# Bias addition on VectorE, one group of value matmuls a trip in the first attention, and another order of query blocks in the second

**Profiler page.** The page is one execution under the profiler, slowest core; times in us unless marked ns, Lnnn a source line. Parts: engine busy times, 40 slices in busy tenths (PEclk is TensorE's granted clock), DMA queues, the critical chain, the costliest instruction groups (busy, mean ns, idle before and its releaser), DMA issues. The chain is left out here.

```text
span 3902.2 us, 57439 instructions
## 1 busy us (share of the span) xinstructions
PE 3479.9 (89%) x22104; PEld 1277.1 (33%) x22104; DVE 2189.5 (56%) x4288; ACT 2973.3 (76%) x3008; POOL 247.5 (6%) x193
## 2 busy tenths in 40 slices
PE   7599999999999999999992997799998999996297
PEld 4222223222222322322241553323222322234154
DVE  8777767766776776777666325324325124246642
ACT  4599999999999999999950114599898998992011
POOL 0200000000000000000000341200000000000143
PEclk9799999999999999999995998899999999998599
DMA  7700003000120003000021336711213022002143
GB/s 229 205 11 7 12 12 61 12 12 12 34 39 12 11 8 66 12 7 9 4 86 42 87 87 220 199 24 31 50 26 69 7 45 50 12 15 92 42 108 67
DMA packets 138763, 207.96 MB, mean 53 GB/s; under 512 B 19184, under 2 KB 85360, under 8 KB 136304
## 3 DMA queue, kind: packets, MB, share of 16 engines
q1 hardware_dynamic: 126192, 187.40, 17.6%
q0 software_dynamic: 12288, 16.79, 2.5%
HBM read 118.91 MB, written 76.55 MB: 50 GB/s over the span
## 5 line engine op out<-in xcount | busy, mean ns | idle before, releaser
L958 ACT ACTIVATE a_probs<-a_scores 128x1024 f32<-128x1024 f32 (+1 forms) x1764 | 1785.1, 1167 | 53.0 <-PE a_scores L930 51.5
L903 PE MATMUL a_sums<-a_probs,a_values 128*32 128x512 f32 x7760 | 1095.9, 607 | 8.8 <-DVE a_out_sb L996 5.5
L958 ACT ACTIVATE b_probs<-b_scores 128x1024 f32<-128x1024 f32 x912 | 968.8, 1286 | 55.7 <-DVE b_scores L1066 35.5
L930 PE MATMUL a_scores<-a_q_split,a_k_split 50*128 50x512 f32 x4096 | 848.7, 457 | 37.1 <-DMA a_q_split<-shift 25.3
L930 PEld LDWEIGHTS a_scores<-a_q_split,a_k_split 50*128 50x128 f32 x4096 | 381.9, 185 | 962.6 <-ACT a_probs L958 786.5
L903 PE MATMUL b_sums<-b_probs,b_values 128*32 128x512 f32 (+3 forms) x4608 | 573.7, 575 | 16.7 <-DVE b_out_sb L996 15.5
L930 PE MATMUL b_scores<-b_q_split,b_k_split 50*128 50x512 f32 (+3 forms) x2304 | 460.4, 441 | 73.3 <-ACT b_probs L958 53.8
L1066 DVE TENSOR_TENSOR b_scores<-b_scores,b_band 128x256 f32<-128x256 f32 (+2 forms) x560 | 182.6, 398 | 611.3 <-PE b_scores L930 611.1
L1044 DVE SCALAR_TENSOR_TENSOR a_powers<-a_powers,a_logs 128x512 f32<-128x512 f32 x648 | 450.6, 695 | 4.1
L930 PEld LDWEIGHTS b_scores<-b_q_split,b_k_split 50*128 50x128 f32 x2304 | 211.8, 187 | 550.5 <-ACT b_probs L958 469.2
L1026 DVE TENSOR_SCALAR a_logs<-a_scores 128x512 f32<-128x512 f32 x216 | 148.3, 687 | 247.8 <-PE a_scores L930 247.8
(11 more groups left out here) (336 smaller groups left out, 2507.0 us busy)
## 6 DMA issues: line engine op xcount, KB each, us to landing
qk_parts<-a_num SPq DMA_DIRECT2D x64, 256.0 KB, 4.0
qk_parts<-b_num SPq DMA_DIRECT2D x64, 256.0 KB, 3.4
a_k_split<-qk_parts SPq DMA_DIRECT2D x96, 128.0 KB, 4.4
a_w<-in_w SPq DMA_DIRECT2D x24, 512.0 KB, 5.3
b_k_split<-qk_parts SPq DMA_DIRECT2D x96, 128.0 KB, 4.4
b_w<-in_w SPq DMA_DIRECT2D x24, 512.0 KB, 5.0
values<-a_v SPq DMA_DIRECT2D x8, 1024.0 KB, 5.7
a_values<-values SPq DMA_DIRECT2D x16, 512.0 KB, 5.8
```

The lines of the kernel that those rows point to most:

```text
L903: last = nc.tensor.matmul(sums[h * 2 * HD:(h + 1) * 2 * HD, lo:lo + w], values[:, k, h * 2 * HD:(h + 1) * 2 * HD], source[:, at:at + w], s ...
L930: last = nc.tensor.matmul(scores[t % DEPTH][:, at:at + w], k_split[k // KEYS][head_rows(h, ROWS), h // 2, k % KEYS * P:(k % KEYS + 1) * P] ...
L958: nc.scalar.activation(probs[t % ring][:, 0:n * QW], scores[t % DEPTH][:, 0:n * QW], ACT.Exp, scale=1.0 if causal else 1 / LOG2E).then_inc ...
```

**Old kernel.**

| | us |
|---|---|
| median of three runs (range) | 3905.73 (3904.13 to 3908.03) |
| the profiled execution, its span | 3903.95, 3902.2 |
| PE busy in the span | 3479.9 (89%) |
| ACT busy | 2973.3 (76%) |
| DVE busy | 2189.5 (56%) |
| POOL busy | 247.5 (6%) |
| first attention, first to last exponential (start) | 151.1 to 1986.4 |
| second attention | 2499.7 to 3523.2 |

**Reference program.**

```python
# x: [1, 4096, 256] f32; 16 heads of 16
x = x + attn_a(layernorm(x))    # rope on q and k, all keys:  softmax(q k^T / 4) v @ Wu.T + bu
x = x + ffn(layernorm(x))       # 8 experts, 512 tokens each, silu(x W1) * (x W3) @ W2
x = x + attn_b(layernorm(x))    # qkv with bias, relative-position bias, causal: softmax(q k^T / 4 + bias) v @ Wout + bout
x = x + ffn(layernorm(x))
```

**Modification.**

1. The eight additions of bias to X leave GpSimd's program. DVE does them, each behind one of the eight divisions of head group 1.
2. In the first attention a tile is put in a trip of its own: where two tiles would be added in the same trip, the later one moves to the next.
3. The second attention takes the blocks in the order 7, 6, 0, 5, 1, 4, 2, 3. The four trips of two banks in place of three (short cycles) stand at the end of a head group and are no longer spread. The output stage after it follows the same order, and the queries of step 2 are loaded after all the key chunks.

```diff
+STEP_ORDER = (7, 6, 0, 5, 1, 4, 2, 3)
...
-        q = QC - 1 - s if causal else s
+        q = blocks[s]
...
-    short = {(i + 1) * cycles // narrow - 1 for i in range(narrow)}
+    short = set(range(cycles - narrow, cycles)) if causal else {(i + 1) * cycles // narrow - 1 for i in range(narrow)}
...
     tile_trip = [max(aside[b][1] if b in aside else trip_of[b] for b, _ in x[2]) for x in tiles]
     assert tile_trip == sorted(tile_trip)
+    if not causal:
+        for i in range(1, TILES):
+            tile_trip[i] = min(max(tile_trip[i], tile_trip[i - 1] + 1), T - 1)
...
-                    if i == 1:
-                        load_block(2)
+            load_block(2)
             load_block(3)
...
-            pool.wait_ge(weights, 48)
-            for c in range(QC):
-                if c >= 1:
-                    pool.wait_ge(based, c)
-                nc.gpsimd.tensor_tensor(X[:, c * R:(c + 1) * R, :], X[:, c * R:(c + 1) * R, :], bias[:, :, :].to_broadcast([P, R, 256]),
-                                        ALU.add).then_inc(based, 1)
-            pool.wait_ge(based, QC)
...
                 nc.vector.tensor_tensor(out_sb[:, s % 2, :], out_sb[:, s % 2, :], inverse[:, s % 2, :], ALU.mult).then_inc(divided, 1)
+                if g == 1:
+                    c = done - 1
+                    dve.wait_ge(weights, 48)
+                    nc.vector.tensor_tensor(X[:, c * R:(c + 1) * R, :], X[:, c * R:(c + 1) * R, :],
+                                            bias[:, :, :].to_broadcast([P, R, 256]), ALU.add).then_inc(based, 1)
...
-    X, num, wu, wg, out_sb, inverse, at = (L[x] for x in ("X", "num", "wu", "wg", "out_sb", "inverse", "order"))
+    X, num, wu, wg, out_sb, inverse, at = (L[x] for x in ("X", "num", "wu", "wg", "out_sb", "inverse", "blocks"))
```

More of the change, by code:

```diff
@@ L688, in _, with attention_plan @@
                                                        P, RMAX).then_inc(reduced, 1)
-def attention_plan(N, causal, ring):
+def attention_plan(N, causal, ring, blocks):
     KT, QC, R = N // P, N // QW, QW // P
@@ L753, in attend @@
     ring = PROBS if causal else PROBS + DEPTH
-    banks, trips, tiles, aside = attention_plan(N, causal, ring)
+    banks, trips, tiles, aside = attention_plan(N, causal, ring, L["blocks"])
     asides = sorted(aside)
@@ L759, in attend @@
     steps = range(QC)
-    block_of = lambda s: QC - 1 - s if causal else s
+    block_of = lambda s: L["blocks"][s]
     banks_before = [sum(x[0] < s for x in banks) for s in range(QC + 1)]
@@ L1091, in _ @@
             dve.wait_ge(ones_set, len(load_order) - 1)
+            dve.wait_ge(based, QC)
     return late
@@ L1706, in build @@
                 blocks, chunks = N // QW, TI // KEYS
-                L = {"order": list(range(blocks))[::1 if rope else -1], "load_order": list(range(chunks))[::1 if rope else -1],
+                L = {"order": list(range(blocks))[::1 if rope else -1], "blocks": list(range(blocks)) if rope else STEP_ORDER,
+                     "load_order": list(range(chunks))[::1 if rope else -1],
                      "X": hold("X", [P, TI, C]), "k_split": {},
```

**Outcome.** The edit saved 0.63% of the run time.

The changed kernel takes 3882.39 us (four runs, 3878.33 to 3886.9), the kernel before 3906.88 us beside it: a ratio of 0.9937 (95% interval 0.992 to 0.9955), 24.5 us less. Forecast were 3866 us, in a range of 3846 to 3885.

The account below looks back on a forecast made before the run. The prediction took ScalarE's exponentials to bound both attentions, leaving only its idle 53.0 and 55.7 us to gain there. Its terms: 3905.7 - 15.5 + 2 - 8 - 16 - 2 = 3866 us, range 3846 to 3885.

Parts of the forecast that it names:

- The bias additions: Start of the first attention: without GpSimd's additions, minus 13.5 us for ScalarE's gap and about 2 more from the clock.
- the 2 us on VectorE: First attention: eight additions of about 1.4 us each, moved to VectorE, put 2 us on the path.
- One group of value matmuls a trip: Steady part of the first attention: one tile a trip evens PE's stream, taking away a third of ScalarE's idle time, minus 8 us.
- The block order: Second attention: light blocks 1 and 0 spread out, 4 us less in each of four head groups, minus 16 us.
- The output stage: Behind the second attention: one inversion fewer is left over at the end, minus 2 us.
- the tile rule's 8: First attention: the 8 us forecast from putting one tile in a trip.

**Why the prediction was right and wrong.**

The direction and the range held: 24.5 us faster, at 3882.39 us of a range of 3846 to 3885, though 2.6 us from its end and in part by luck. The gain was overestimated, 40 us forecast, and two of its four terms were wrong in kind. The main cause of the measured gain is that GpSimd's bias additions left the start of the first attention, and the main cause of the shortfall is one store that the transfer queue issues too late for the new block order: with it moved ahead, and nothing else changed, the kernel is 20.1 us faster.

**The bias additions: right.** The forecast was 13.5 us for the gap at the start of the first attention and 2 for PE's clock behind it, less 2 us for the additions on VectorE. On GpSimd they lasted from 178.4 us to 199.5 us, and in that time VectorE's instructions came one by one between GpSimd's: the first of these rows reads PSUM and came ahead of them, the others read SBUF (timeline of VectorE, kernel before).

```profile
177.81 0.69 DVE L1026 TENSOR_SCALAR a_logs<-a_scores 128x512 f32<-128x512 f32 x1 [0.54 <-PE a_scores L930]
178.41 2.90 DVE L1044 SCALAR_TENSOR_TENSOR a_powers<-a_powers,a_logs 128x512 f32<-128x512 f32 x1
181.23 2.60 DVE L1029 TENSOR_SCALAR a_turns<-a_logs 128x512 f32<-128x512 f32 x1
183.75 2.86 DVE L1044 SCALAR_TENSOR_TENSOR a_powers<-a_powers,a_logs 128x512 f32<-128x512 f32 x1
```

An instruction of 0.69 us took 2.8 to 2.9, and ScalarE lost 13.67 us in one wait. After the change the same stretch of 22 us has ScalarE busy for 21.84, and in the 22 us behind it for 21.82 us at a clock of 1.00, where it had been 17.89 at 0.81. The first attention is 12.5 us shorter; with the additions put back alone it is 13.1 us longer again and the kernel takes 3902.6 us. That matches the 13.5 us net of the forecast, though not term by term: the stretch behind the gap gave 3.9 us where 2 were put, 3.1 went in the 27 us ahead of the gap (ScalarE 16.84 us against 19.89 before), and the 2 us on VectorE are not seen. The Trainium skill, "SBUF — State Buffer", section "SBUF: two separate sides", calls the port pair that VectorE shares with GpSimd "an exclusive lock, not a bandwidth split", taken for a whole instruction, where VectorE reads two inputs in SBUF or runs in a two-port mode and GpSimd reads SBUF. By that rule such an instruction waits out one of GpSimd's. The rows agree for those with two inputs; TENSOR_SCALAR, which has one, took 0.42 us alone and 2.6 us here and was held up like them, but no row shows in which mode it ran. Where the additions went, no engine is shown waiting for them: 1.22 us each, eight in each attention, where 1.4 was estimated.

**One group of value matmuls a trip, 8 us: wrong.** The forecast took the 25 us of idle time in the steady part for unevenness of PE's work. Without the rule the first attention took 1821.6 us, with it 1822.8, and the rule adds a wait of 0.96 us in each head group. The step that failed is the assumption that PE had room to be evened out: in the steady stretch from 222 to 610 us it was busy for 384.2 of 388 us before the change, more than ScalarE (382.1), and for 384.0 after it. That PE's load is what leaves ScalarE its idle time there fits these rows but was not tested.

**The block order, 16 us out of the second attention: wrong for this kernel.** The forecast was that light blocks spread out would make ScalarE wait less for VectorE's band additions, 4 us in each head group. The attention became 5.4 us longer, which is no more than it varies by between profiles of the same code, and certainly not 16 shorter. The step that failed is that only VectorE's load around the light blocks was counted, not what a light block needs in order to end. It ends four trips after the block ahead of it, and its sums go to the buffer half whose earlier content is stored by the queue only after the load of the next head group's key chunk. The store came late in three of four head groups, VectorE waited for it for 12.5 us in all, and ScalarE lost 4.69, 6.04 and 5.29 us in one wait each. PE's clock, already down before the wait, stayed down: 0.60 over 30 us in one group, where 1.0 is 2.4 GHz and 0.50 is 1.2 GHz. With that store moved ahead of the loads, and nothing else, the kernel took 3862.25 us, the attention 1011.8 us, and the clock of that stretch was 0.94. With the descending order restored alone it took 3876.78 us. So with the store where it was the order lost about 6 us by the medians (8 with each taken against the kernel before beside it), in runs that overlap. In the attention it is 1019.3 us with the descending order against 1028.9 to 1035.5 us in three profiles with the new one. With the store moved, the new order is 14.5 us ahead of the descending one as run.

The gain that was forecast did not come from the order either. ScalarE's waits for the bands fell from 35.5 to 19.8 us, but with the descending order restored in the changed kernel they are 14.1 us, and the longest of 3.62 us is gone there too. The order itself adds to them. What took them away is another edit; the narrow trips moved to the end of a head group, which shift the other trips against the blocks and for which the forecast had no term, are the likely one, and this was not tried alone.

**The output stage, 2 us: right in kind, much too small.** One division instead of two is left for it, as forecast. The kernel before spends this on the second one, in front of an addition that the rest of the stage waits for:

```profile
3544.80 3.35 DVE L1159 RECIPROCAL b_inverse<-b_inverse 128x512 f32<-128x512 f32 x1
3548.17 0.69 DVE L1161 TENSOR_TENSOR b_out_sb<-b_out_sb,b_inverse 128x512 f32<-128x512 f32 x1
3548.78 1.22 DVE L1163 TENSOR_TENSOR b_X<-b_X,b_py 128x1024 f32<-128x1024 f32 x1
```

After the change the addition follows the block before it directly (at 3531.16, no reciprocal between): 4.0 us for the one division, where 2 were forecast. Besides, the last copy of sums of the attention waited 3.80 us for a store before and 1.93 us for PE's sums after, and started 7.7 us behind the start of the last exponential before and 1.9 us after. The forecast had no term for that. From the last exponential to the last gate copy it is 78.3 us before and 66.9 after; with the descending order restored alone it is 74.8, so 7.9 us are the order's. The copy more than covers the other 3.5 us: with the descending order it already starts 2.9 us behind the exponential, not 7.7, and waits for no store. Which edit freed it is open.

By stages the sum is minus 12.5, plus 5.4, minus 11.4 and minus 2.0 in the other stages, 20.5 us between the profiled spans; the medians differ by 24.5. The time fell into the range because the output stage gave 9 us more than forecast while the second attention gave 21 less and the first 9 less, most of this the tile rule's 8, not because the terms were right.

**What to carry to other kernels.**

When steps of unequal size are reordered, look at the shortest distance between two uses of each double buffer, and follow the release of that buffer through the queue that issues it: a store that is ready can stand behind loads that wait for something later. Put stores ahead of loads that have time to spare. Before evening out an engine's work, look how much it idles there. When one wait vanishes with several edits made together, put each back before one of them gets the credit. Count work left over for a serial stage at full price, since nothing covers it there, and check whether GpSimd and VectorE are both working in SBUF before any small job is called free.

**What the runs showed of the hardware.**

- VectorE and GpSimd finished one instruction each in turn over SBUF, eight and eight in some 21 us: with GpSimd's additions of 1024 columns running (2.4 to 2.7 us each), VectorE's instructions of 0.69 and 0.42 us took 2.8 to 2.9 and 2.6 us. With VectorE idle the same additions took 2.38 us.
- PE's clock fell to 0.50 in head group 1 behind a pause of 2.60 us in PE's work. With the store moved PE worked on, and the clock was 1.00 again in 2861 to 2863 us; in the changed kernel PE stood for another 4.50 us, the clock was 0.50 still in 2873 to 2878 us though PE was busy without a break, and ScalarE lost another 4 us in 2868 to 2882 us. One moved store was worth 20 us in the whole kernel, with 16.0 us in the three waits themselves.
- Code that is the same can take different times in its profiles: the second attention of the changed kernel took 1028.9 us, and 1035.5 us in a kernel that differs only in the first attention. VectorE's waits for the store were the same in both (12.5 and 12.3 us).
